# Two positions per attention matmul, distance quarters behind the first planes, and an unpadded middle third in the projection

**Profile.** The page is one execution under the profiler, slowest core; times in us unless marked ns, Lnnn a source line. Parts: engine busy times, 40 slices in busy tenths (PEclk is TensorE's granted clock), DMA queues, the critical chain, the costliest instruction groups (busy, mean ns, idle before and its releaser), DMA issues.

```text
span 16752.1 us, 193411 instructions
## 1 busy us (share of the span) xinstructions
PE 14382.7 (86%) x76008; PEld 9218.3 (55%) x76008; DVE 11021.5 (66%) x18651; ACT 5599.5 (33%) x8880; POOL 2644.3 (16%) x1901
## 2 busy tenths in 40 slices
PE   8978898788997898978989788897888978899788
PEld 3566535665356653566535665356644566445664
DVE  8545876459764597645976458764587735877358
ACT  3223333233332333323333233333333323333233
POOL 0011400114001140011400114001140012300113
PEclk9878998799987999879988799987998879988799
DMA  2356512565125652256522565215652166521665
GB/s 74 73 134 185 139 47 72 135 186 138 49 69 147 176 136 53 66 150 172 136 54 64 154 172 133 56 62 159 166 135 53 63 165 164 131 52 63 165 165 131
DMA packets 1043032, 1944.78 MB, mean 116 GB/s; under 512 B 49186, under 2 KB 796066, under 8 KB 1041956
## 3 DMA queue, kind: packets, MB, share of 16 engines
q1 hardware_dynamic: 891556, 1192.72, 28.7%
q0 software_dynamic: 150528, 739.33, 15.6%
HBM read 1392.88 MB, written 503.32 MB: 113 GB/s over the span
## 4 chain that ended last, share of the span: by engine, by line
PE 62%; DMA 15%; DVE 13%; issue 7%; ACT 1%; SPq 1%; POOL 1%; POOLq 0%; DVEq 0%; ACTq 0%
PE bank L1222 18%; PE bank L1336 11%; DMA arena<-x_normed,idxr 10%; PE bank L1245 7%; PE bank L1286 5%; PE bank L1267 5%; DVE arena L1135 5%; DVE arena L1123 5%; PE bank L1254 4%; DMA arena<-x_normed 3%; PE bank L1383 2%; PE bank L1316 2%; DVE arena L1149 1%; PE bank L1295 1%; PE bank L1298 1%
## 5 line engine op out<-in xcount | busy, mean ns | idle before, releaser
L1383 PE MATMUL bank<-arena,cst 128*128 128x380 f32 (+1 forms) x9120 | 3308.5, 508 | 556.0 <-DVE arena L1135 552.5
L933 DVE SCALAR_TENSOR_TENSOR arena<-arena,dwt 128x512 f32<-128x512 f32 x5376 | 3593.8, 745 | 0.0
L1222 PE MATMUL bank<-arena,diag 128*128 128x512 f32 x6912 | 3061.0, 597 | 0.0
L829 ACT ACTIVATE arena<-arena 128x1520 f32<-128x1520 f32 (+2 forms) x1152 | 1670.9, 1452 | 3151.8 <-DVE arena L1123 2910.0
L1383 PEld LDWEIGHTS bank<-arena,cst 128*128 128x128 f32 x9120 | 1759.3, 199 | 1700.7 <-DVE arena L1135 693.1
L1336 PE MATMUL bank<-arena 126*120 126x216 f32 x9728 | 1918.3, 359 | 645.6 <-ACT arena L803 394.3
L1123 DVE SCALAR_TENSOR_TENSOR arena<-arena,small 128x1520 f32<-128x1520 f32 (+2 forms) x1152 | 2000.0, 1774 | 585.2 <-DMA arena<-x_normed,idxr 357.2
L1222 PEld LDWEIGHTS bank<-arena,diag 128*128 128x128 f32 x6912 | 1279.0, 189 | 1776.0 <-issue 1769.5
L1336 PEld LDWEIGHTS bank<-arena 126*120 126x120 f32 x9728 | 1840.9, 190 | 694.1 <-issue 655.2
L642 POOL DMA_INDIRECT arena<-x_normed,idxr x896 | 1604.5, 1791 | 2490.8 <-DVE arena L1123 2361.6
L1135 DVE SCALAR_TENSOR_TENSOR arena<-arena 128x1520 bf16<-128x1520 f32 (+2 forms) x1152 | 1931.8, 1711 | 14.6 <-ACT arena L829 12.1
(11 more groups left out here) (165 smaller groups left out, 11932.9 us busy)
## 6 DMA issues: line engine op xcount, KB each, us to landing
arena<-x_normed SPq DMA_DIRECT2D x384, 756.0 KB
arena<-x_rows SPq DMA_DIRECT2D x160, 768.0 KB, 7.0
v_pieces<-arena SPq DMA_DIRECT2D x128, 768.0 KB, 3.3
arena<-v_pieces SPq DMA_DIRECT2D x192, 512.0 KB, 17.0
arena<-in_x SPq DMA_DIRECT2D x128, 768.0 KB, 6.0
x_rows<-arena SPq DMA_DIRECT2D x128, 768.0 KB, 4.3
x_rows<-arena POOLq DMA_DIRECT2D x32, 3072.0 KB, 14.2
arena<-in_x POOLq DMA_DIRECT2D x32, 3072.0 KB, 14.9
```

The lines of the kernel that those rows point to most:

```text
L829: nc.scalar.activation(rows(zz[at_ % 4])[:, r0:r1, kj:kj + WM], rows(yy[c % 2])[:, r0:r1, kj:kj + WM], ACT.Copy, bias=MAGIC if k % 2 == 0 ...
L933: ins = nc.vector.scalar_tensor_tensor(a, tap(t, j), dwt[:, t, j:j + 1], a, ALU.mult, ALU.add)
L1222: last = mm(bank[6 + q % 2][:, :], diag[:, t - 6, j, :], pre[:, t, j // 3:j // 3 + 4, j % 3:j % 3 + 128], start=(j == 0), stop=(j == 8))
L1383: last = mm(dst, wgt, rows(src)[:, a:z, kj:kj + WM], start=False, stop=False, skip_group_check=True)
```

**Old kernel.**

| | before |
|---|---|
| median of 3 runs | 16755.78 us (16754.85 to 16781.49) |
| the profiled execution's own time | 16753.81 us |
| its span | 16752.1 us |
| TensorE matmul busy | 14382.7 us, 86% |
| VectorE busy | 11021.5 us, 66% |
| ScalarE busy | 5599.5 us, 33% |
| GpSimd busy | 2644.3 us, 16% |
| mean granted TensorE clock | 0.876 |

**Reference program.**

```python
qkv = jnp.einsum('bhwc,cd->bhwd', x, qkv_w)
qkv = lax.conv_general_dilated(qkv, dw_w, window_strides=(1, 1), padding='SAME', ...)
q, k, v = jnp.split(qkv, 3, axis=-1)
q = q.reshape(b, heads, c_head, hw)
k = k.reshape(b, heads, c_head, hw)
v = v.reshape(b, heads, c_head, hw)
...
attn = jnp.einsum('bncs,bnds->bncd', q, k)
attn = jax.nn.softmax(attn * temperature[None], axis=-1)
out = jnp.einsum('bncd,bnds->bncs', attn, v).reshape(b, h, w, c)
out = jnp.einsum('bhwc,cd->bhwd', out, proj_w)
...
x = x + _L0_conv_ref(_gn(x), ...)
x = x + _L1_conv_ref(_gn(x))   # distances, nearest channels, products, folded back
```

**Modification.** The query-key product takes two positions at a time: the columns of q and k for positions u and u + 128 form 96 columns, the 96 x 96 result is copied from PSUM to SBUF, and two matmuls with rows of the identity add its two diagonal sub-blocks into a 48 x 48 result in another bank. The value buffer keeps the two halves of a segment in separate stretches, so that the projection's input has its middle third as two blocks of 64 partitions; the projection's weights are stored without zero rows, and the two matmuls of the middle third use 64 partitions each. The even and the odd pixel go to different banks, and ScalarE copies them in two instructions. In GRAM, GpSimd waits for the first planes before it issues the load of quarter 1, and loads quarter 3 after the store of quarter 1; two of the four parts of quarter 0 are loaded at the start of the last MIX phase. A line that adds two semaphore names is left out of the diff.

```diff
--- before.py
+++ after.py
@@ -155,7 +155,7 @@
         w_lo = sb("w_lo", [128, 3 * C])
         w_hi = sb("w_hi", [128, 3 * C])
         zeros = sb("zeros", [64, 128])
-        pw = sb("pw", [128, 4, C])
+        pw = sb("pw", [128, 3, C])
         dwt = sb("dwt", [128, 9, 9])
         tcol = sb("tcol", [128, 2])
         ablk = sb("ablk", [128, 128])
@@ -222,6 +222,7 @@
         o0 += 3 * 512
         assert o0 <= ARENA, o0
         junk = small[:, 1536:1792]
+        raw = [small[0:2 * CH, 1024 + 96 * i:1120 + 96 * i] for i in range(2)]
         sq = small[:, 0:96]
         nrm = small[:, 96:160]
         nsq = small[:, 160:224]
@@ -236,7 +237,7 @@
 
 
         VB = 2 * NQ
-        vb = arena[:, VB:VB + 16384].rearrange("p (e a w) -> p e a w", e=64, a=2)
+        vb = arena[:, VB:VB + 16384].rearrange("p (a e w) -> p a e w", e=64, a=2)
         vbf = arena[:, VB:VB + 16384].rearrange("p (m w) -> p w m", w=128)
         ob = arena[:, 0:12288].rearrange("p (c w) -> p c w", w=128)
         obf = arena[:, 0:12288].rearrange("p (q w) -> p q w", w=384)
@@ -369,8 +370,8 @@
             sp.dma_start(tcol[:, :], temp).then_inc(setup_dma, 16)
 
             sp.wait_ge(setup_done, 2)
-            for n, a, z in ((0, 0, 0), (0, 1, 1), (1, 0, 1), (1, 1, 2), (2, 0, 2), (3, 1, 0)):
-                sp.dma_start(pw[a:128:2, n, :], proj_w[64 * z:64 * z + 64, :]).then_inc(setup_dma, 16)
+            for n, a, z in ((0, 0, 0), (0, 1, 1), (1, 0, 1), (1, 1, 2), (2, 0, 2), (2, 1, 0)):
+                sp.dma_start(pw[64 * a:64 * a + 64, n, :], proj_w[64 * z:64 * z + 64, :]).then_inc(setup_dma, 16)
 
             sp.dma_start(xnd[0:PAD].rearrange("(a n) -> a n", a=1), zrow[:, :]).then_inc(setup_dma, 16)
             sp.dma_start(xnd[PAD + IMG:].rearrange("(a n) -> a n", a=1), zrow[:, :]).then_inc(setup_dma, 16)
@@ -391,6 +392,10 @@
 
                 ob_ = outf[b, :]
                 end_phase(sp, STATS)
+
+                def load_part(j):
+                    sp.dma_start(xs[0].rearrange("p (r a) c -> p r (a c)", a=2)[:, 4 * j:4 * j + 4, :],
+                                 pairs(x1d, 4 * j, 4)).then_inc(S[f"x1_loaded{j}"], 16)
 
                 for hp in range(2):
                     for n in range(STEPS + 3):
@@ -437,12 +442,15 @@
                                 for a in range(2):
 
                                     src = vd[64 * s:64 * s + 64, :].rearrange("e (r a j w) -> j a r e w", a=2, j=3, w=128)
-                                    sp.dma_start(vb[64 * s + j:64 * s + CH:3, :, a, :], src[j, a]).then_inc(S["v_loaded"], 16)
+                                    sp.dma_start(vb[64 * s + j:64 * s + CH:3, a, :, :], src[j, a]).then_inc(S["v_loaded"], 16)
 
 
                     sp.wait_ge(S["conv_done"], 48 * (hp + 1))
                     load_v()
                     end_phase(sp, QKV0 + 2 * hp)
+                    if hp:
+                        load_part(0)
+                        load_part(1)
                     for j in range(9):
                         if j < 8:
                             if j >= 2:
@@ -455,12 +463,8 @@
                     for i in range(2):
                         sp.wait_ge(S[f"x1_stored{i}"], 64 * (hp + 1))
                     end_phase(sp, MIX0 + 2 * hp)
-
-                def x1_part(j):
-                    return xs[0].rearrange("p (r a) c -> p r (a c)", a=2)[:, 4 * j:4 * j + 4, :]
-
-                for j in range(4):
-                    sp.dma_start(x1_part(j), pairs(x1d, 4 * j, 4)).then_inc(S[f"x1_loaded{j}"], 16)
+                load_part(2)
+                load_part(3)
 
                 planes = xnd[PAD:PAD + IMG].rearrange("(y h w) -> h y w", y=H, w=C)
                 sp.wait_ge(S["fk_padded"], 2)
@@ -540,7 +544,6 @@
         def _(pool):
 
             pool.memset(zeros[:, :], 0.0)
-            pool.memset(pw[:, :, :], 0.0)
             pool.memset(ablk[:, :], 0.0)
             pool.memset(tick[:, :], 0.0)
             pool.memset(arena[:, 39216:ARENA], 0.0)
@@ -595,9 +598,10 @@
                     pool.wait_ge(S["xn_ready"], j + 1)
                     pool.dma_start(pairs(xnd[PAD:PAD + IMG], 4 * j, 4),
                                    quarter(0)[:, 4 * j:4 * j + 4, :]).then_inc(S[f"part_stored{j}"], 16)
+                pool.wait_ge(S["fk_loaded0"], 48)
                 x1_quarter(1)
+                store_normed(1, 5)
                 x1_quarter(3)
-                store_normed(1, 5)
                 store_base(0)
                 pool.wait_ge(S["base_stored0"], b * 16 + 16)
                 pool.tensor_tensor(tick[:, 1:2], tick[:, 0:1], tick[:, 0:1], ALU.add)
@@ -791,7 +795,9 @@
 
                             act.wait_ge(S["x1_measured"], 8 * hp + j - 1)
                         act.wait_ge(S["projected"], 32 * hp + i + 1)
-                        nc.scalar.activation(x1t[j % 2][:, r, :], bank[4 + i % 3][:, 0:384], ACT.Copy).then_inc(S["lifted"], 1)
+                        for a in range(2):
+                            last = nc.scalar.activation(x1t[j % 2][:, r, C * a:C * a + C], bank[2 + 2 * (i % 3) + a][:, 0:C], ACT.Copy)
+                        last.then_inc(S["lifted"], 1)
                     end_phase(act, MIX0 + 2 * hp)
                 root(1)
 
@@ -944,6 +950,10 @@
                                     chain[0] += 1
                                     summed[t % 3] = chain[0]
 
+                    dve.wait_ge(S["raw_done"], hp + 1)
+                    for s in range(2):
+                        last = nc.vector.tensor_copy(raw[s], bank[s][0:2 * CH, 0:2 * CH])
+                    last.then_inc(S["raw_taken"], 1)
                     for s in range(2):
                         r = slice(64 * s, 64 * s + CH)
                         dve.wait_ge(S["norm_done"], hp + 1)
@@ -953,7 +963,7 @@
                         dve.wait_ge(S["root_ready"], 2 * hp + s + 1)
                         link(nc.vector.reciprocal(rn[r, 0:49], nsq[r, 0:49]))
                         link(nc.vector.tensor_tensor(rq[r, :], rn[r, 0:1], tcol[r, hp:hp + 1], ALU.mult))
-                        link(nc.vector.scalar_tensor_tensor(lg[r, :], bank[s][r, 0:CH], rq[r, :], rn[r, 1:49], ALU.mult, ALU.mult))
+                        link(nc.vector.scalar_tensor_tensor(lg[r, :], bank[6 + s][r, 0:CH], rq[r, :], rn[r, 1:49], ALU.mult, ALU.mult))
                         link(nc.vector.tensor_reduce(mx[r, :], lg[r, :], AX, ALU.max))
                         nc.vector.tensor_scalar(nmx[r, :], mx[r, :], -1.0, None, ALU.mult).then_inc(S["lg_ready"], 1)
                     for s in range(2):
@@ -1259,13 +1269,21 @@
                     pe.wait_ge(S["xt_ready"], 3 * STEPS * (hp + 1))
 
                     pe.wait_ge(S["conv_done"], 48 * (hp + 1))
-                    qv = qb.rearrange("p (c u) -> p u c", u=SEG)
-                    kv = kb.rearrange("p (c u) -> p u c", u=SEG)
-                    for u in range(SEG):
+                    qv = qb.rearrange("p (c u) -> p u c", u=SEG // 2)
+                    kv = kb.rearrange("p (c u) -> p u c", u=SEG // 2)
+                    for u in range(SEG // 2):
                         for s in range(2):
                             r = slice(64 * s, 64 * s + 64)
-                            last = mm(bank[s][64 * s:64 * s + CH, 0:CH], qv[r, u, :], kv[r, u, :],
-                                      start=(u == 0), stop=(u == SEG - 1))
+                            last = mm(bank[s][0:2 * CH, 0:2 * CH], qv[r, u, :], kv[r, u, :],
+                                      start=(u == 0), stop=(u == SEG // 2 - 1))
+                    last.then_inc(S["raw_done"], 1)
+
+                    pe.wait_ge(S["raw_taken"], hp + 1)
+                    pe.wait_ge(S["v_copied"], 24 * (hp + 1))
+                    for s in range(2):
+                        for z in range(2):
+                            mm(bank[6 + s][64 * s:64 * s + CH, 0:CH], c_("ident")[0:2 * CH, z:2 * CH:2],
+                               raw[s][:, z:2 * CH:2], start=(z == 0), stop=(z == 1))
                     pe.wait_ge(S["squared"], hp + 1)
                     for s in range(2):
                         r = slice(64 * s, 64 * s + 64)
@@ -1290,12 +1308,12 @@
                         if i >= 3:
 
                             pe.wait_ge(S["lifted"], 32 * hp + i - 2)
-                        bk = bank[4 + i % 3]
+                        even, odd = bank[2 + 2 * (i % 3)], bank[3 + 2 * (i % 3)]
                         w3 = obf[:, i, :].rearrange("p (q w) -> p w q", w=3)
-                        mm(bk[:, 0:C], w3[:, 0, :], pw[:, 0, :], start=True, stop=False)
-                        mm(bk[:, 0:C], w3[:, 1, :], pw[:, 2, :], start=False, stop=True)
-                        mm(bk[:, C:2 * C], w3[:, 1, :], pw[:, 3, :], start=True, stop=False)
-                        mm(bk[:, C:2 * C], w3[:, 2, :], pw[:, 1, :], start=False, stop=True).then_inc(S["projected"], 1)
+                        mm(even[:, 0:C], w3[:, 0, :], pw[:, 0, :], start=True, stop=False)
```

(5 more changed lines are left out.)

**Forecast.** It took the value load to cap the product's gain, and TensorE, then input rows, to bound the projection. Gains of 160, 64 and 40 us were summed as about 250 us, giving 16510 us, range 16390 to 16660.

**Outcome.** Faster: a run takes 1.5% less time than it did.

The changed kernel takes 16498.09 us (median of 4 runs, 16494.37 to 16537.34) against 16755.31 us before (4 runs); the ratio is 0.985 with a 95% interval of 0.9831 to 0.987. The profiled execution of after took 16537.34 us, the longest of its four, so differences between the two traces come out some 40 us smaller than between the medians.

The account below looks back on a forecast made before the run.

Parts of the forecast that it names:

- Product, 45 to 60 us in place of 74: Query-key product, 16 times: half the records, both sides doubled, expected 45 to 60 us instead of 74, copies 2 us more.
- 64-row tiles that run side by side: Query-key product: two tiles in different rows should run together, giving the expected 45 to 60 us.
- the two lines of the QKV product: QKV product, evidence for overlap: two supposedly row-tiled lines take 2.89 us for a step, the first 1.87 us.
- Gain capped near 12 us by the value load: Query-key product: 64 us of value transfers cap the gain near 12 us; 10 us taken, 160 us in all.
- Projection 4 us faster per stage: Projection, 16 times: each stage 4 us faster, 64 us in all.
- four matmuls become about three slots: Projection, per row: four matmuls become about three slots, near 1.05 us, against 1.41 us per row before.
- bound from the input rows: Projection: input loads bind next; groups of four rows cannot go below some 5 us each, against 5.6 before.
- Distance phase 5 us faster per image: Distances, 8 times: first planes about 15 us instead of 26.39, half given back; 5 us each, 40 us in all.
- The way to slower: Query-key product: 64-row tiles do not overlap, records about 160 ns, product about 90 us, kernel near 16900 us; slower 0.09.

**Why the prediction came out right, and which steps were wrong.**

**The total was near by two errors that cancel, which is luck.** 16510 us was forecast and 16498.09 us measured. The forecast gave the query-key product 160 us of gain, the projection 64 and the distance phase 40; these add to 264 us, where its sum says about 250. Against the changed kernel, the old product took 288 us more, 128-row tiles in the projection 80 us less, and the old order of the distance loads 39 us more, the last with overlapping intervals.

**The main cause: instructions reach TensorE in time now.** Before, the product was 1024 records of about 55 ns, while the pieces of v that the value mix needs were loaded beside it. TensorE's instructions also come by DMA, in packets of 16 KB for 128 records and their weight loads; under the value load they let batches of 128 begin only every 10 to 13 us where 7.08 us were needed, and TensorE stood still for 18.4 of 74 us, each time until 2.8 to 3.7 us after a packet began to move. Two positions per matmul give half the records, each twice as long, so that 128 of them last 13.6 us. The stretch up to the value mix fell from 78.6 to 61.0 us, 16 times. The proof is the old one-position product with the value load held back: same instructions, no gap, 54.8 us from first to last start, where it took 73.1 us under the load and the two-position product takes 53.8 us. The matmul work itself became hardly cheaper. The margin is thin: over all 16 products before, batches began up to 13.9 us apart, and a batch now lasts 13.6 us.

The Trainium skill, "Runtime: NRT & Kernel Launch", section "Instruction fetch mechanics", says that an engine's instructions are fetched in blocks of 16 KiB, 256 instructions, through a DMA queue of its own, and calls crossing a block's border "mostly hidden". The trace agrees on the block: 8 packets, 0.13 MB together, for 1024 records and as many weight loads. It differs on the hiding, with 2.71 to 6.26 us shown at each of four borders while value pieces were loading.

**Product, 45 to 60 us in place of 74: the number held, the reason did not.** It took 54 us. The prediction let the gain come from 64-row tiles that run side by side and did not name the gaps, though they stand in the chain before as "issue". The tiles do run side by side, but the change did not add that. With two positions the matmul records begin two at a time, at most 15 ns apart, one pair every 0.21 us; with one position and the value load held back they do so too, one pair of half the columns every 0.11 us. Of the two lines of the QKV product that the prediction took as evidence, the one of 1.87 us uses all 128 rows and is not row-tiled.

**Gain capped near 12 us by the value load: wrong.** The prediction multiplied the DMA share of 0.87 by 74 us and took 64 us as the least time of the load (74 less 64 is 10, not 12). A share is not wall time: the share of a stretch with little but the value load is 1.24, above one. The load takes about 52 us from its first issue in the trace before. The gain was 17.6 us a stage in place of the 10 forecast, and no wait for the value pieces shows ahead of the value mix after the change either. They are not far from it: the last piece now lands some 56 us after the product's first matmul, and the value mix begins after 61.0 us.

**Projection 4 us faster per stage: wrong in sign, and the second error.** The step was that four matmuls become about three slots, near 1.05 us a row. The two 64-row matmuls do start together, so the overlap is there. What was not priced is the way into and out of them: between a 128-row and a 64-row tile the next weight load no longer hides under the running matmul. Two such changes a row cost about 0.25 us each beyond the slots, and the row grew from 1.41 to 1.56 us, the stage from 52.4 to 58.5 us. With 128-row tiles put back, and the second bank and the two copies kept, a row takes 1.41 us and the kernel 16418.41 us. The prediction's bound from the input rows, some 5 us for a group of four, was not reached after the change, where a group takes 6.2 us, and stays untested.

The Trainium skill, "TensorEngine Tiling (Array Packing)", section "Tiling Modes", states under its key properties that "Mode switching requires drain", and that tiles work in parallel. The trace agrees with both: 0.17 us idle before the weight load at each change, and the two 64-row matmuls of a projection row starting within 0.01 us.

**Distance phase 5 us faster per image: held, as far as it was measured.** The first planes took 28.1 us from issue to use before and 16.3 us after, near the 15 forecast, and most of the 11.7 us was lost again to later loads: the phase became 4.7 us shorter in the traces, and the old order of the quarter loads alone costs 39 us in 8 images, between kernels whose intervals overlap. Loading two parts of quarter 0 earlier did not act visibly: VectorE started on them right behind the statistics in both traces.

**The way to slower** was that the two 64-row tiles of the product do not overlap and a record takes 160 ns (512 of them would be 82 us, where the prediction says about 90). A record took 106 ns, and the tiles overlap.

**What to carry to other kernels.**

Idle time marked "issue" every 128 small matmul records, while other transfers fill the DMA engines, was instruction fetch here, and is worth testing for. Fewer and longer instructions removed it though they saved hardly any matmul time. Moving the transfers away removed it too, but cost 454 us here, as nothing else hid them. Cutting a matmul's rows to 64 between matmuls of 128 rows can lose more at the changes of tile shape than the overlap gives: zero rows were cheaper here by 80 us; keeping tiles of one shape together was not tried. A mean DMA share times a stretch is not the least time of the transfers; read the time from the first issue to the last landing.

**What the runs showed of the hardware that was not expected.**

The clock of small matmuls did not follow their idle time. Busy time by stretch of the kernel before shows the product's first records:

```profile
8747.50:8752.00 4.50, 4.50 (x85) 4.50 (x86) 0.00 (x0) 4.18 (x15) 0.00 (x0) 0.93 0.44 178
8752.00:8758.00 6.00, 6.00 (x117) 6.00 (x116) 0.00 (x0) 2.80 (x12) 0.00 (x0) 0.50 0.83 114
```

TensorE came from the convolution at a granted clock of 1.00 and fell to 0.50 while its records still followed each other without a gap; the one-position product without any gap ran at 0.55, the two-position product of the same image at 1.00. The value mix after that product, 40.00 of 40 us busy, was back at 0.50. Still the one-position product took 54.8 us for 1024 records of 48 columns and the two-position product 53.8 us for 512 of 96, so the time per column was nearly the same at either level. What sets the clock, and what sets the time per column, was not tried and stays open.
